# Layer-0 experts: from 128-token tiles in float32 to 256-token groups in high and low parts, with weights fetched per group

## What was changed

The sorted rows are padded to groups of 256 tokens, 39 groups in all. In the tile loop the operands of both products are split into a high part (a cast to fp32r on ScalarE) and a low part (the value less the high part, on VectorE), and each product is three fp32r matmuls: high by high, high by low, low by high. In the up product the weights are stationary and 256 tokens move, so that h comes out turned and its transposes are gone. The weights are no longer read from resident SBUF arrays: the dispatch block also writes all transposed weights (8 experts, 1 MB up and 1 MB down each) to DRAM on ScalarE's queue and waits for that, and the loop fetches 2 MB of them for each group, also where the expert is the same as before, and splits them again. `split_product` is an older helper of the kernel:

The diff, without the lines that the old tile loop takes out:

```diff
@@ route
-def route(nc, sh, name, experts, top_k, tiles, gate_w, gate_b, slots, weights, table, chosen, beside=None, beside_out=None, load=None):
+def route(nc, sh, name, experts, top_k, tiles, gate_w, gate_b, slots, weights, table, chosen, beside=None, beside_out=None, load=None, granule=P):
...
-                pool.iota(steps32[:], [[P, TILES]], base=0, channel_multiplier=0, **exact).then_inc(s_const, 1)
+                pool.iota(steps32[:], [[granule, TILES]], base=0, channel_multiplier=0, **exact).then_inc(s_const, 1)
...
-                step.then(dve.tensor_scalar(need[:], need[:], float(P), None, ALU.mult))
+                step.then(dve.tensor_scalar(need[:], need[:], float(granule), None, ALU.mult))
...
+class ExpertRows:
+    def __init__(self, nc, experts, up, down):
+        self.up = nc.dram_tensor("up_rows", [experts * P, up], F32, kind="Internal").ap()
+        self.down = nc.dram_tensor("down_rows", [experts * P, down], F32, kind="Internal").ap()
+def l0_experts(nc, sh, scratch, rows_of, gate_w, expert_bias, w_up, w_down):
 
     E, K, I = 8, 2, 1024
     IC = I // P
-    NT = 72
+    GROUP = 2 * P
+    NP = (2 * BATCH * SEQ + E * (GROUP - 1)) // GROUP
     with ExitStack() as outer:
         sb, ps, sem = alloc(nc, outer, "e0")
         slots = sb("slots", [P, K, TILES], U32)
         weights = sb("weights", [P, K, TILES])
-        table = sb("table", [1, NT], I32)
+        table = sb("table", [1, NP], I32)
         with ExitStack() as ctx:
             sb, ps, sem = alloc(nc, ctx, "e0w")
             upT = sb("upT", [P, E, KC, I])
@@ -2635,14 +2644,15 @@
             with ExitStack() as prep:
                 sb, ps, sem = alloc(nc, prep, "e0p")
                 up_nat = sb("up_nat", [P, IC, DIM])
-                route(nc, sh, "e0r", E, K, NT, gate_w, expert_bias, slots, weights, table, None,
-                      TurnedUp(sh, "up", w_up, up_nat, 2), upT)
+                route(nc, sh, "e0r", E, K, NP, gate_w, expert_bias, slots, weights, table, None,
+                      TurnedUp(sh, "up", w_up, up_nat, 2), upT, granule=GROUP)
             with ExitStack() as send:
                 sb, ps, sem = alloc(nc, send, "e0s")
                 xs = sb("xs", [P, BUFFERS, DIM])
                 down_nat = sb("down_nat", [P, KC, I])
                 down = TurnedDown(sh, "down", w_down, down_nat, 4)
                 down.allocate(ps, sem)
+                s_rows = sem("rows_written")
                 vector, pool = dispatch_programs(nc, sh, sem, K, slots, xs, scratch.tokens, 0)
                 per = TILES // E
                 with nc.Block() as block:
@@ -2654,146 +2664,243 @@
                         for e in range(E):
                             down.turn(pe, e)
 
+                    @block.scalar
+                    def _(act):
+                        for e in range(E):
+                            act.dma_start(rows_of.up[e * P:(e + 1) * P, :], upT[:, e].rearrange("p k i -> p (k i)")).then_inc(s_rows, 16)
+                        for e in range(E):
+                            act.wait_ge(down.drained, down.FILLS * (e + 1))
+                            act.dma_start(rows_of.down[e * P:(e + 1) * P, :],
+                                          downT[:, e].rearrange("p c d -> p (c d)")).then_inc(s_rows, 16)
+                        act.wait_ge(s_rows, 16 * 2 * E)
                     @block.vector
                     def _(dve):
                         vector(dve, lambda t: down.take(dve, t // per, downT) if t % per == per - 1 else None)
 
...
+        l0_experts_tiles(nc, sh, scratch, rows_of, table, E, NP)
+        l0_experts_combine(nc, sh, scratch, slots, weights, NP * GROUP)
+def l0_experts_tiles(nc, sh, scratch, rows_of, table, E, NP):
+    I = 1024
+    IC = I // P
+    W = KC * I
+    TOK = 2 * P
+    BANKS = 4
+    with ExitStack() as ctx:
+        sb, ps, sem = alloc(nc, ctx, "e0x")
+        both = lambda name, shape: [sb(f"{name}_{part}", shape, F32R) for part in ("high", "low")]
+        xg = sb("xg", [P, 2, 2, DIM])
+        xT = both("xT", [P, 2, KC, TOK])
+        up_raw = sb("up_raw", [P, 2, KC, I])
+        down_raw = sb("down_raw", [P, 2, IC, DIM])
+        up_w = both("up_w", [P, 2, KC, I])
+        down_w = both("down_w", [P, 2, IC, DIM])
+        h = sb("h", [P, BANKS, 2 * TOK])
+        hT = both("hT", [P, 2, IC, TOK])
+        y = sb("y", [P, 2, 2, DIM])
+        t_ps = ps("t_ps", [P, 512])
+        up_ps = [ps(f"up_ps{n}", [P, 512]) for n in range(BANKS)]
+        y_ps = [ps(f"y_ps{n}", [P, 512]) for n in range(2)]
+        s_x = [sem(f"tokens_loaded{n}") for n in range(2)]
+        s_u = [sem(f"up_loaded{n}") for n in range(2)]
+        s_d = [sem(f"down_loaded{n}") for n in range(2)]
+        s_st = [sem(f"result_stored{n}") for n in range(2)]
+        s_tp, s_xh, s_t, s_uh, s_ul, s_dh, s_dl = (sem("x_turned_in_psum"), sem("x_high"), sem("x_turned"), sem("up_high"),
+                                                   sem("up_split"), sem("down_high"), sem("down_split"))
+        s_upp, s_h, s_hh, s_hl, s_yp, s_y = (sem("up_in_psum"), sem("gelu_ready"), sem("h_high"), sem("h_split"),
+                                             sem("y_in_psum"), sem("y_ready"))
+        tokens = scratch.tokens.rearrange("(n p) d -> p n d", p=P)
+        results = scratch.results.rearrange("(n p) d -> p n d", p=P)
+        UNROLLED = 5
+        def over_groups(engine, step):
+            for i in range(-2, 2):
+                step(i, i % 2)
+            with engine.Fori(1, (NP - UNROLLED) // 2) as pair:
+                for p in range(2):
+                    step(2 * pair + p, p)
+            for i in range(NP - UNROLLED, NP):
+                step(i, i % 2)
+        assert (NP - UNROLLED) % 2 == 0
+        def there(i):
+            return not isinstance(i, int) or 0 <= i < NP
+        def loads(i, p):
+            return 16 * (i // 2 + 1) if isinstance(i, int) else 8 * (i - p) + 16
+        with nc.Block() as block:
+            @block.sync
+            def _(sp):
+                def fetch_x(i, p):
+                    sp.dma_start(xg[:, p], tokens[:, bass.ds(2 * i, 2), :]).then_inc(s_x[p], 16)
+                def expert(i):
+                    return sp.value_load(table[0:1, bass.ds(i, 1)], min_val=0, max_val=E - 1)
+                def fetch_up(i, p, after=0):
+                    e = expert(i)
+                    if not isinstance(after, int) or after:
+                        sp.wait_ge(s_ul, after)
+                    sp.dma_start(up_raw[:, p].rearrange("p k i -> p (k i)"), rows_of.up[bass.ds(e * P, P), :]).then_inc(s_u[p], 16)
+                def fetch_down(i, p, after=0):
+                    e = expert(i)
+                    if not isinstance(after, int) or after:
+                        sp.wait_ge(s_dl, after)
+                    sp.dma_start(down_raw[:, p].rearrange("p c d -> p (c d)"),
+                                 rows_of.down[bass.ds(e * P, P), :]).then_inc(s_d[p], 16)
                 for i in range(2):
+                    fetch_x(i, i)
+                    fetch_up(i, i)
+                for i in range(2):
+                    fetch_down(i, i)
+                def step(i, p):
+                    if there(i + 4):
+                        sp.wait_ge(s_tp, i + 3)
+                        fetch_x(i + 4, p)
+                        fetch_up(i + 4, p, KC * (i + 3))
+                    if there(i + 3) and there(i + 1):
+                        fetch_down(i + 3, 1 - p, KC * (i + 2))
+                    if there(i):
                         sp.wait_ge(s_y, i + 1)
+                        sp.dma_start(results[:, bass.ds(2 * i, 2), :], y[:, p]).then_inc(s_st[p], 16)
...
+            @block.tensor
+            def _(pe):
+                def turn(i, p):
+                    pe.wait_ge(s_x[p], loads(i, p))
+                    wait_past(pe, s_t, i)
+                    for k in range(KC):
+                        for t in range(2):
+                            last = pe.transpose(t_ps[:, k * TOK + t * P:k * TOK + (t + 1) * P], xg[:, p, t, k * P:(k + 1) * P],
+                                                sh.ident[:])
+                    last.then_inc(s_tp, 1)
+                def up(i, p):
+                    pe.wait_ge(s_t, i + 1)
+                    pe.wait_ge(s_ul, KC * (i + 1))
+                    for n in range(BANKS):
+                        wait_past(pe, s_h, BANKS * (i - 1) + n + 1)
+                        for c in range(2):
+                            at = slice((2 * n + c) * P, (2 * n + c + 1) * P)
+                            last = split_product(pe, up_ps[n][:, c * TOK:(c + 1) * TOK],
+                                                 [([w[:, p, k, at] for w in up_w], [a[:, p, k, :] for a in xT]) for k in range(KC)])
+                        last.then_inc(s_upp, 1)
+                def down(i, p):
+                    pe.wait_ge(s_hl, BANKS * (i + 1))
+                    pe.wait_ge(s_dl, KC * (i + 1))
+                    wait_past(pe, s_y, i - 1)
```

(127 more changed lines are left out.)

## The computation

```python
def _L0_ffn_ref(x, gate_w, expert_bias, w_up, w_down):
    E, K, I = 8, 2, 1024                      # x: 4096 tokens x 256
    logits = jnp.einsum('bsh,eh->bse', x, gate_w) + expert_bias
    weights = jax.nn.softmax(logits, axis=-1)
    top_w, top_i = jax.lax.top_k(weights, K)
    top_w = top_w / (jnp.sum(top_w, axis=-1, keepdims=True) + GATE_EPS)
    sparse_w = ...                            # top_w at the two chosen experts
    for e in range(E):
        h = jax.nn.gelu(jnp.einsum('bsh,ih->bsi', x, w_up[e]), approximate=False)
        y = jnp.einsum('bsi,hi->bsh', h, w_down[e])
        out = out + sparse_w[..., e:e + 1] * y
    out = (out - mu) * jax.lax.rsqrt(var + LN_EPS)
    return out + x
```

## Baseline

| what | value |
|---|---|
| time, median of 3 | 3484.83 us |
| time of the profiled execution | 3511.71 us |
| its span | 3510.0 us |
| granted TensorE clock, mean | 0.888 |
| PE / PEld busy | 80% / 62% |
| DVE / ACT / POOL busy | 53% / 34% / 21% |
| dispatch block, first to last indirect DMA | 1024.9 to 1116.2 us |
| tile loop, first turn of x to last copy of y | 1126.6 to 1710.3 us |
| up product (L2723), 72 tiles | PE 264.6 us, 576 records |
| down product (L2741), 72 tiles | PE 260.5 us, 1152 records |
| turning h (L2732), 72 tiles | PE 74.9 us, 576 records |

### One profiled run, no edit

How to read it: one execution, slowest core, us unless ns; L and a number is a source line. 1 busy time by engine, 2 the same in 40 slices (tenths; PEclk the granted TensorE clock), 3 DMA queues, 4 the chain that set the end, 5 groups by cost and what they waited for, 6 DMA issues and landing times. The chain is left out here.

```text
span 3510.0 us, 57335 instructions
## 1 busy us (share of the span) xinstructions
PE 2799.3 (80%) x18151; PEld 2188.7 (62%) x18152; DVE 1855.9 (53%) x4215; ACT 1190.3 (34%) x3060; POOL 742.7 (21%) x665
## 2 busy tenths in 40 slices
PE   3877699999753999999408999999996888964497
PEld 3766578888642777777306777777775856643263
DVE  4555389888442222222256666666666567735223
ACT  1330133333320111111235545554553467640121
POOL 0000144445124000000332333333333001100303
PEclk9998699999865999999759999999998989975695
DMA  7000000000133111111230000000000733333463
GB/s 278 0 0 2 0 1 1 0 0 0 49 121 123 33 33 33 33 33 33 61 98 1 1 1 0 0 0 0 0 0 30 235 95 86 89 98 107 135 180 117
DMA packets 165356, 184.99 MB, mean 53 GB/s; under 512 B 22208, under 2 KB 152464, under 8 KB 163728
## 3 DMA queue, kind: packets, MB, share of 16 engines
q1 hardware_dynamic: 136464, 144.86, 13.4%
q0 software_dynamic: 9216, 25.18, 2.2%
q10 hardware_dynamic: 19584, 13.79, 1.2%
HBM read 115.57 MB, written 68.19 MB: 52 GB/s over the span
## 5 line engine op out<-in xcount | busy, mean ns | idle before, releaser
L1580 POOL TENSOR_TENSOR a_prob<-a_prob,a_rden 128x1024 f32<-128x1024 f32 x128 | 242.4, 1894 | 603.6 <-DVE a_rden L1610 603.6
L1531 ACT ACTIVATE a_prob<-a_s_ps,a_ntop 128x256 f32<-128x256 f32 x512 | 236.8, 475 | 353.2 <-DVE a_ntop L1605 353.2
L2723 PE MATMUL e0x_up_ps<-e0w_upT,e0x_xgT 128*128 x576 | 264.6, 603 | 0.8 <-ACT e0x_xgT L2766 0.6
L2789 DVE COPY e0x_y<-e0x_y_ps 128x256 f32<-128x256 f32 x72 | 30.6, 425 | 438.8 <-PE e0x_y_ps L2741 438.8
L2741 PE MATMUL e0x_y_ps<-e0w_downT,e0x_hT 128*128 x1152 | 260.5, 379 | 1.0 <-DVE e0x_hT L2782 1.0
L2741 PEld LDWEIGHTS e0x_y_ps<-e0w_downT,e0x_hT 128*128 128x128 f32 x1152 | 218.8, 190 | 61.3 <-issue 35.2
L2826 POOL DMA_INDIRECT e0c_ya<-sorted_results,e_slots x64 | 62.5, 977 | 622.9 <-PEq L2817 596.1
L2197 DVE TENSOR_REDUCE x1a_top<-x1a_s_ps 128x4 f32<-128x1024 f32 x128 | 156.0, 1222 | 71.1 <-PE x1a_s_ps L2058 69.4
L2143 ACT ACTIVATE x1a_prob<-x1a_st_ps,x1a_mask_now 128x512 f32<-128x512 f32 x256 | 162.7, 688 | 88.5 <-PE x1a_st_ps L2074 86.4
L1605 DVE TENSOR_REDUCE a_ntop<-a_s_ps 128x4 f32<-128x1024 f32 x128 | 156.4, 1222 | 65.5 <-PE a_s_ps L1456 65.5
L2723 PEld LDWEIGHTS e0x_up_ps<-e0w_upT,e0x_xgT 128*128 128x128 f32 x576 | 104.6, 191 | 106.9 <-issue 106.4
(11 more groups left out here) (554 smaller groups left out, 7692.4 us busy)
## 6 DMA issues: line engine op xcount, KB each, us to landing
x_qk<-head_rows SPq DMA_DIRECT2D x384, 64.0 KB
head_rows<-x1p_rows_out SPq DMA_DIRECT2D x32, 512.0 KB, 4.1
e1w_ew<-in_L_ffn_expert_w_dram SPq DMA_DIRECT2D x8, 2048.0 KB, 17.9
sorted_tokens<-zeros SPq DMA_DIRECT2D x12, 1024.0 KB, 21.5
e1x_xg<-sorted_tokens SPq DMA_DIRECT2D x96, 128.0 KB, 2.3
sorted_results<-e1x_y ACTq DMA_DIRECT2D x96, 128.0 KB, 2.4
e0x_xg<-sorted_tokens SPq DMA_DIRECT2D x72, 128.0 KB, 2.0
sorted_results<-e0x_y SPq DMA_DIRECT2D x72, 128.0 KB, 1.7
```

Of the source, the lines that this page charges most:

```text
L1531: last = act.activation(prob[:, h % RING, n, t, :], s_ps[:, n, t * SEQ:(t + 1) * SEQ], ACT.Exp, bias=ntop[:, h % RING, n, t:t + 1], accum_ ...
L1580: last = pool.tensor_tensor(p, p, scale_of, ALU.mult)
L2723: last = pe.matmul(up_ps[half][:], xgT[:, p, k, :], upT[:, bass.ds(e, 1), k, half * 512:(half + 1) * 512].rearrange("p a d -> p (a d)"), s ...
```

## On the chip

New time over old: 0.9729, so faster.

The changed kernel takes 3388.55 us, median of 4 runs (3387.38 to 3392.49), against 3484.56 us before: a ratio of 0.9729 with a 95% interval of 0.9712 to 0.9746, 96.0 us less. The prediction was 3415 us, range 3385 to 3460 us: the time lies in the range, 4 us above its lower end.

What follows compares the result with a forecast made beforehand. The prediction took TensorE to bound the tile loop and summed 3485 - 109 (loop) + 20 (fill and drain) + 19 (dispatch block) = 3415 us. Its range was 3385 to 3460 us in 8 cases of 10.

Steps and rivals of the forecast that it cites:

- The forecast of 12.0 us a group: Tile loop: TensorE needs 11.5 us for 96 matmuls plus about 0.5 us; 468 us for 39 groups, 109 us less.
- hide beneath TensorE: Tile loop: ScalarE needs some 10.5 us a group, VectorE similar or less, both under TensorE's 12.0 us.
- the fetches of 2 MB for each group: Tile loop: each group moves 2.6 MB, 220 GB/s at this pace, against an estimated 360 GB/s in full.
- The feared pace of 15 us: Tile loop: fetches or up-to-down chain don't overlap; loop 585 us plus fill, kernel about 3530 us; slower by over 0.2%: 0.09.
- Fill and drain: Tile loop: 4.5 MB must land and be split first, and one gelu chain drains; an estimated 20 us given back.
- 15 to 20 us more to it: Dispatch block: writing 16.8 MB more makes it last some 15 to 20 us longer, 19 us in the sum.
- 47 + 47 = 94 us: Dispatch block: 47 us of DMA time for the new writes plus 47 us already there, about 94 us needed.
- the 87 us window: Dispatch block before the change: the stretch over which the forecast read a DMA share of 0.54, 47 us.
- 360 GB/s: DMA engines: estimated full rate, from 277 GB/s at a share of 0.77 at the kernel's start.
- The forecast of -70 us: Whole kernel: 109 us less in the loop, 20 us back for fill and drain, 19 us for dispatch; 3485 to 3415 us.

## Review

### Why the kernel became faster, and where the forecast was off

**Main cause.** TensorE sets the pace of the first layer's expert loop before and after the change, and the change gives it less to do. The loop lasted 582.1 us (72 tiles of 8.01 us) and lasts 475.4 us (39 groups of 11.95 us): 106.7 us less. By far the largest part is the split of the products. With the whole change in place, but one float32 product in place of three fp32r ones, the kernel took 3480.27 us, no measurable difference from the 3484.56 us of before, and the loop 564.8 us at 14.25 us a group. The split is thus worth 91.7 us of the 96.0 us, 89.4 us of them in the loop. The reason in the rows: the float32 product of 256 columns takes 0.43 us (16 of them in 6.91 us), the three fp32r matmuls 3 x 0.12 = 0.36 us; 32 such products a group and the same 4 transposes give the 14.25 and 11.95 us. The Trainium skill, "FP8 and Floating Point Precision", section "TensorE Precision Notes", says that true FP32 takes 4 passes, all four products of high and low parts. The trace fits that but does not count the passes: a quarter of 0.43 us is 0.11 us, and the change leaves out the fourth product, low by low. Each of its three matmuls takes 0.12 us, though, so that 0.07 us are gained per product and not a quarter of 0.43 us.

**Why the turned h alone brings almost nothing.** With float32 products kept, the new loop is only 17.3 us shorter (582.1 to 564.8 us). Turning h had cost 0.87 us a tile, 72 x 0.87 = 63 us; in the timeline of before it starts at 1247.36 us and the next up product at 1248.23 us:

```profile
1247.36 1.04 PE L2732 MATMUL e0x_h_ps<-ident,e0x_h 128*128 128x128 f32 x8
```

But 39 groups of 256 are 78 tiles of 128 where there were 72; the 3 groups more cost 3 x 14.25 = 43 us of that pace, and the later fill some 4 us. These parts are worked out, not run one by one; together they give 16 us. That transposes cost their full time on TensorE was measured in the new loop: 16 dummy ones in each group made the pace 1.73 us longer, 0.11 us each, the loop 67.1 us and the kernel 71.2 us. The three parts are not independent: the 43 us of padding shrink to 36 us at 11.95 us a group.

**Pace.** The forecast of 12.0 us a group, taken from an fp32r train of the attention (0.12 us for each of 96 matmuls, and 0.5 us for transposes and gaps), was right: 11.95 us. So was the claim that ScalarE (334.72 us busy in 450 us) and VectorE (324.53 us) hide beneath TensorE, and that the fetches of 2 MB for each group do: the DMA share is 0.58 and TensorE busy for 450 of 450 us. The feared pace of 15 us from a chain that doesn't overlap did not come.

**Fill and drain.** The forecast added 20 us for them on top of the difference of the pure paces. The step is mis-sized: the loop lasts 475.4 us for 39 x 11.95 = 466 us of groups, 9.4 us of fill and drain, and the loop before had 582.1 - 576.7 = 5.4 us of its own, which the forecast never took off. The net cost is 4 us. The forecast let 4.5 MB land and be split first; TensorE began the first up product 7.5 us after its first turning of x, as soon as the first group's up weights were split:

```profile
1123.38 1.12 PE L2790 MATMUL e0x_t_ps<-ident,e0x_xg 128*128 128x128 f32 x4 [19.16 <-DMA e0x_xg<-sorted_tokens]
1130.86 0.55 PE L68 MATMUL e0x_up_ps<-e0x_xT_high,e0x_up_w_high 128*128 128x256 f32 x1 [1.79 <-DVE e0x_up_w_low L2867]
```

**Dispatch block.** The forecast gave 15 to 20 us more to it, for 16.8 MB of weights written to DRAM. The direction was right, the term was mis-sized, and its base was an execution that wasn't typical. A second profile of the kernel before has the block at 81.0 us, not 92.1 us, and the changed kernel at 93.3 us: 12.3 us more. With 2 MB written in place of 16.8 MB it is 81.4 us again and the kernel 8.3 us faster, though its routing took 4 us more. That the writes cost this is shown by that run; how they do it is read from the profiles. Without them, GpSimd sets the length: it issues one of 64 indirect transfers every 1.27 us and waits for little else. With them the DMA engines are at 0.94 and 354 GB/s, where they were at 0.61 and 207 GB/s, the loads of the down weights land after 7.6 us in place of 4.8 us, the indirect transfers after 5.5 us in place of 3.2 us. VectorE, which both copies the turned weights out and prepares the tokens for GpSimd, waited 28.4 us for turned weights where it had waited 4.0 us. GpSimd's waits for VectorE within the block, without the one for the block's first tokens, grew from 1.2 us to 15.3 us, 13.2 us of them in two waits:

```profile
1037.62 0.95 POOL L2613 DMA_INDIRECT sorted_tokens<-e0s_xs,e_slots  x1 [7.80 <-DVE e0s_xs L2604]
1052.78 0.95 POOL L2613 DMA_INDIRECT sorted_tokens<-e0s_xs,e_slots  x1 [5.38 <-DVE e0s_xs L2604]
```

The forecast added both demands on the DMA engines, 47 + 47 = 94 us. The engines were in fact busy for 87 us, 0.94 of the 92.6 us from the first to the last indirect transfer. But 94 us against the 87 us window that the forecast read, or the 92 us of the whole block, give 2 to 7 us more and not 15 to 20 us: that step did not follow from its own numbers. Against the first profile, which it went by, the block grew by 1.2 us only. It took no account of the floor that GpSimd sets, nor that the full rate would be higher than 360 GB/s: 354 GB/s at 0.94 is 377 GB/s. The Trainium skill, "HBM Reference", section "Specifications (TRN2)", says that a core streaming alone measures well above its share of 358 GB/s. The changed kernel's trace agrees at the start of the loop, where 375 GB/s were moved at a share of 0.96; the page's 425 GB/s were not seen over such a stretch:

```profile
1122.00:1145.00 23.00, 16.37 (x107) 15.60 (x108) 14.21 (x16) 16.83 (x22) 0.00 (x0) 0.70 0.96 375
```

**The sum.** -110.7 us (72 x 8.01 less 39 x 11.95), +4 us fill, +12.3 us dispatch, +1.5 us of block borders make -93 us. The profiled spans differ by 97.3 us (3483.2 to 3385.9), of which 4.1 us lie in the routing. Those 4.1 us aren't owed to the new loop or to the writes: the routing took 85.5 us in the profile of the changed kernel, and 89.5 us in each of its three variants (one float32 product, dummy transposes, one expert's weights written), whose routing is the same code. The granted clock was higher there: 0.74 over the first 70 us of the routing, against 0.70 with one float32 product; why is open. The gain seems to be in the timed runs too, as the dummy transposes made the loop 67.1 us longer and the kernel 71.2 us. So some 92 to 93 us of the measured 96.0 us are explained by the change itself. The forecast of -70 us was short of that by 16 us for the fill, 7 us for the dispatch and 2 us for the pace, less 1.5 us for block borders that it left out. Its mechanism was right and both terms that it gave back were too large, which is why the time fell at the lower end of its range.

### What to carry to other kernels

Where TensorE is busy for all of a float32 stage, three fp32r products of high and low parts are worth a sixth of the product's time (here 0.36 for 0.43 us), if ScalarE and VectorE have the room to split the operands each time; count their work per group, and DMA traffic for refetches, against TensorE's pace before anything else. When the tile grows, price its padding at the new pace (here 43 of the 63 us that the missing transposes gave). And before a stage's length goes into a sum, see whether the profiled execution agrees with the timed median: of 27 us of difference 21 us sat in the two blocks that stand beside the changed loop.

### What the runs showed that was not expected

One kernel's profiled executions differ by block and not evenly. In the first profile of the kernel before, the dispatch block (92.1 us against 81.0 us) and the mixing block (99.5 us against 89.3 us) were each some 10 us longer than in the second, and both are blocks of 64 indirect transfers; the tile loop differed by 1.2 us. What lengthened them in that execution is open; in its dispatch block 19.4 us of VectorE's waits for turned weights are put to "remote", nothing that this core shows, and none in the second. Two indirect blocks of unchanged code can thus fake a gain of 20 us in a comparison of single profiles.

An fp32r matmul of 256 columns with weights of its own starts every 0.12 us at the full clock (2.4 GHz), with PEld busy for 450 of 450 us beside PE. At the low clock (1.2 GHz), in the fill of the changed loop, the same matmuls start every 0.213 us, and half of that would be 0.107 us. Doubling the clock thus doesn't quite halve the distance. Whether the loading of the weights takes the other 0.013 us is not shown, as no run keeps the weights from one matmul to the next:

```profile
1131.21 0.42 PE L68 MATMUL e0x_up_ps<-e0x_xT_low,e0x_up_w_high 128*128 128x256 f32 x1
...
1135.69 0.41 PE L68 MATMUL e0x_up_ps<-e0x_xT_low,e0x_up_w_high 128*128 128x256 f32 x1
```

From the first to the second of these lines are 21 starts in 4.48 us, at a granted clock of 0.50:

```profile
1131.20:1135.70 4.50, 4.50 (x23) 4.50 (x23) 4.03 (x5) 4.01 (x5) 0.00 (x0) 0.50 1.02 415
```
